# Graph attention on one core: PV in fp32 on 32-column tiles of the array, P^T copied once

## The chip, the cores and the metric

One NeuronCore of a Trainium2 chip runs the whole program; the other cores are idle. The metric is the device time of one execution in microseconds (us), the median over runs. The engines are TensorE (PE; its weight loads are listed apart as PEld), VectorE (DVE), ScalarE (ACT), GpSimd (POOL) and SyncE (SP, here only a queue of DMAs).

## The reference, cut to what matters

The input x is (16, 512, 256): 16 batches of 512 nodes with 256 features, all in fp32. Two graph layers follow each other, each with a residual and a layer norm. The change touches the first.

```python
q, k, v = split_heads(h @ Wq.T + bq), ...          # 8 heads of 32
scores = jnp.einsum('bhqd,bhkd->bhqk', q, k) * scale
scores = jnp.where(mask, -jnp.inf, scores)          # adjacency 512x512, one for all batches
attn = jax.nn.softmax(scores, axis=-1)
out = jnp.einsum('bhqk,bhkd->bhqd', attn, v)        # "PV"
return out @ Wo.T + bo                              # output projection
...
x = _layernorm(x + _L0_gnn_ref(x, adj, ...))
x = _layernorm(x + _L1_gnn_ref(x, adj, ...))
```

The second layer has one head: a linear map to 128 features, additive attention logits with a leaky ReLU, a masked softmax over the 512 nodes, and the product with the mapped features.

## The kernel before, in words

**Steps.** A batch is 16 steps (u = 0 to 15): the half of the 512 query rows is u // 8, the head is u % 8. One step handles 256 query rows of one head, as two tiles s = 0, 1 of 128 rows. The 256 steps of all batches (g = 16 b + u) form one software pipeline. In it TensorE makes the scores of step g + 4 (lines 347 to 355), VectorE adds the mask of g + 3 and finds the row minimum (734 to 740), ScalarE takes the exponential of g + 2 (589 to 593), GpSimd normalises g + 1 (957 to 962), and TensorE transposes the normalised P of g into two banks of PSUM, eight 128x128 transposes (357 to 363). `probs` is a ring of four buffers.

**P^T and PV.** ScalarE casts a transposed tile to fp32r as `pt_hi` (595 to 599), VectorE subtracts that from the tile and writes the rest as `pt_lo` (746 to 750). One step later TensorE multiplies both with V (`pv`, 365 to 377). V is laid out for this by GpSimd (`v_split`, 937 to 955): `v_cols` has, for each head, 128 columns, with V's high part in 32 of them and its low part in the next 32; even heads use the first 64 columns, odd heads the last 64, and the rest are zeros. So one head is 4 key tiles x 2 parts of P = 8 matmuls with 128 stationary columns and 256 moving ones, and two heads in a row add into the same PSUM bank `o_bank`. After every second head ScalarE and VectorE copy the bank out as `ot_hi` and `ot_lo` (`ot_high`, 611; `ot_low`, 752), a block of 128 rows per pair of heads, in which the high-V and low-V parts of a head stand in different rows.

**Output projection.** Because of that, `wo_hi` and `wo_lo` hold each row of Wo's transpose twice. SyncE loads Wo with four DMAs that duplicate its columns (274 to 279), TensorE turns it (433 to 438). `out_projection` (380 to 387) makes, for one tile of 128 rows, 4 blocks x 3 products (high by high, low by high, high by low; lines 327 to 329) = 12 matmuls of 256 columns; both tiles of a half are 24.

**What sets the order.** Each engine's program is written out by hand, one list of "beside" work per engine (448 for TensorE, 644 for ScalarE, 1013 for GpSimd) that says in which step of a batch each part of the next batch's projections and of the previous batch's second layer stands. On TensorE a step is: the eight transposes, PV of the step before, the two score matmuls, then the beside work (556 to 566). ScalarE: both casts of P^T, in even steps `ot_high`, two exponentials, beside work (697 to 709). VectorE: two masks with a reciprocal between, beside work, both subtractions, in even steps `ot_low`. GpSimd: the normalisation, then beside work. Semaphores tie them together; engines run their lists in order. The first two batches, the last one and the drain behind it are written out, the 13 between are a loop on every engine. SyncE loads x and copies Q and K by DMA into a stacked layout (`stack_rows`, 247 to 253), gated on VectorE's low parts of K.

## Time and profile before

| | |
|---|---|
| median of 3 runs | 1067.96 us (1067.5 to 1069.81) |
| profiled execution, first to last instruction | 1066.9 us |
| what lies around that span, median less span | 1.1 us |
| mean granted TensorE clock | 0.980 of 2.4 GHz |
| TensorE matmuls (PE) | 1010.9 us busy, 7572 instructions |
| TensorE weight loads (PEld) | 933.3 us |
| VectorE / ScalarE / GpSimd | 951.6 / 902.2 / 755.9 us |
| DMA queues | 70.43 MB, 26% of 16 engines' time on the queue of SP |

The profile has no time of the profiled execution beside its span; sums below start from the span. "Busy" adds up an engine's instructions. Matmuls are pipelined and their ends are modelled, so a matmul's record is longer than the distance to the next one, and TensorE's rate is read from the distance of starts. A row of the timeline gives start, duration, engine, line and operation, then what is written and what is read; "x8" stands for eight merged records. A row of a group gives the shapes, the count, the busy time, the mean of one in ns, and the engine's idle time ahead of them with what ended it.

### The profile page before, as it was taken

The page shows a single profiled execution, that of the slowest core. Times are in us where ns is not written, and L with a number is a line of the kernel's source. Part 1 is how long each engine was busy: PE and PEld are TensorE (multiplying, and loading weights), DVE is VectorE, ACT ScalarE, POOL GpSimd, SP SyncE. Part 2 cuts the span into 40 slices and gives each one's busy share as a digit, 9 for nine tenths or more (in the row PEclk, how much of TensorE's full clock was granted, in tenths as well). Part 3 has the DMA queues.
Part 4 walks back from the last instruction along what each step waited for, and adds up shares of the span by engine and source line. Part 5 has one row for each costly group of instructions (what it writes and reads, how often), then busy time and mean ns, then how long its engine had stood idle before and what let it go on. Part 6 is the DMA issues. An engine that isn't in the chain of part 4 may idle for free.

```text
span 1066.9 us, 27277 instructions
## 1 busy us (share of the span) xinstructions
PE 1010.9 (95%) x7572; PEld 933.3 (87%) x7572; DVE 951.6 (89%) x2584; ACT 902.2 (85%) x2149; POOL 755.9 (71%) x1215
## 2 busy tenths in 40 slices
PE   5799999999999999999999999999999999999874
PEld 4688999989989999998999999899999989999773
DVE  5699898999989899998989999898999989999843
ACT  3587988979898897989989798998979899897943
POOL 3546678686777877677786767778676776867844
PEclk9699999999999999999999999999999999999986
DMA  8223051502215140231514023151402315041000
GB/s 199 48 57 83 21 120 40 118 22 73 64 39 118 39 114 14 74 73 39 118 39 107 12 77 80 39 118 39 99 20 69 88 39 118 25 104 29 22 14 27
DMA packets 54146, 70.43 MB, mean 66 GB/s; under 512 B 11488, under 2 KB 29280, under 8 KB 54112
## 3 DMA queue, kind: packets, MB, share of 16 engines
q1 hardware_dynamic: 53728, 68.97, 26.0%
q0 software_dynamic: 384, 1.05, 0.4%
q8 instruction: 16, 0.26, 0.1%
q14 instruction: 18, 0.15, 0.0%
HBM read 11.27 MB, written 8.39 MB: 18 GB/s over the span
## 4 chain that ended last, share of the span: by engine, by line
PE 79%; DVE 5%; issue 4%; ACT 4%; SPq 4%; DMA 1%; POOL 1%; ACTq 0%; DVEq 0%; POOLq 0%
PE o_bank L374 20%; PE pt_bank L361 20%; PE s_bank L354 9%; PE m L327 6%; PE m L329 6%; PE m L328 6%; PE m L404 6%; SPq L252 4%; PE m L487 3%; ACT probs L592 3%; PE m L398 2%; PE m L494 1%; PE m L322 1%; DVE pt_lo L749 1%; DVE y L765 1%
## 5 line engine op out<-in xcount | busy, mean ns | idle before, releaser
L961 POOL TENSOR_SCALAR probs<-probs,rden 128x512 f32<-128x512 f32 x512 | 375.9, 747 | 205.3 <-DVE rden L744 199.1
L592 ACT ACTIVATE probs<-probs,row_min 128x512 f32<-128x512 f32 x512 | 371.5, 742 | 11.5 <-DVE row_min L738 11.5
L738 DVE CUSTOM_DVE_ANT_0 probs<-s_bank,mask 128x512 f32<-128x512 f32 x512 | 347.1, 678 | 17.9 <-PE s_bank L354 9.2
L749 DVE TENSOR_TENSOR pt_lo<-pt_bank,pt_hi 128x512 fp32r<-128x512 f32 x512 | 327.4, 679 | 27.6 <-ACT pt_hi L599 27.4
L599 ACT CAST pt_hi<-pt_bank 128x512 fp32r<-128x512 f32 x512 | 282.2, 613 | 80.0 <-PE pt_bank L361 79.8
L361 PE MATMUL pt_bank<-ident,probs 128*128 128x128 f32 x2048 | 281.8, 276 | 18.3 <-DVE pt_lo L749 14.7
L374 PE MATMUL o_bank<-pt_hi,v_cols 128*128 128x256 f32 x1024 | 277.8, 303 | 0.0
L361 PEld LDWEIGHTS pt_bank<-ident,probs 128*128 128x128 f32 x2048 | 229.5, 141 | 51.4 <-POOL probs L961 24.6
L374 PE MATMUL o_bank<-pt_lo,v_cols 128*128 128x256 f32 x1024 | 256.4, 283 | 0.0
L374 PEld LDWEIGHTS o_bank<-pt_hi,v_cols 128*128 128x128 f32 x1024 | 194.4, 190 | 0.0
L374 PEld LDWEIGHTS o_bank<-pt_lo,v_cols 128*128 128x128 f32 x1024 | 194.1, 190 | 0.0
L354 PE MATMUL s_bank<-k_stack,q_stack 96*128 96x512 f32 x512 | 166.0, 405 | 11.2 <-DMA k_stack<-k_hi 10.7
L995 POOL TENSOR_TENSOR edge<-edge,p1t 128x512 f32<-128x512 f32 x64 | 83.6, 1309 | 38.0 <-ACT p1t L608 38.0
L592 ACT ACTIVATION_READ_ACCUMULATOR probs<-probs,row_min 128x1 f32 x512 | 109.1, 213 | 0.0
L354 PEld LDWEIGHTS s_bank<-k_stack,q_stack 96*128 96x128 f32 x512 | 83.0, 191 | 16.2 <-DMA k_stack<-k_hi 7.6
L327 PE MATMUL m<-wo_hi,ot_hi 128*128 128x256 f32 x256 | 73.0, 285 | 0.0
L779 DVE CUSTOM_DVE_ANT_0 edge<-edge,mask 128x512 f32<-128x512 f32 x64 | 60.7, 952 | 13.3 <-POOL edge L995 13.3
L329 PE MATMUL m<-wo_hi,ot_lo 128*128 128x256 f32 x256 | 71.8, 281 | 0.0
L617 ACT CAST ot_hi<-o_bank 128x256 fp32r<-128x256 f32 x128 | 49.5, 387 | 26.4 <-PE o_bank L374 26.3
L328 PE MATMUL m<-wo_lo,ot_hi 128*128 128x256 f32 x256 | 71.6, 280 | 0.0
L404 PEld LDWEIGHTS m<-h,p1t 128*128 128x128 f32 x512 | 63.3, 195 | 3.9 <-ACT p1t L695 2.0
L404 PE MATMUL m<-h,p1t 128*128 128x128 f32 x512 | 64.0, 279 | 1.4 <-ACT p1t L695 1.4
(89 smaller groups left out, 1735.9 us busy)
## 6 DMA issues: line engine op xcount, KB each, us to landing
q_stack<-q_hi SPq DMA_DIRECT2D x128, 128.0 KB, 2.3
k_stack<-k_hi SPq DMA_DIRECT2D x124, 128.0 KB, 2.3
x_in<-in_x_dram SPq DMA_DIRECT2D x16, 512.0 KB, 3.4
q_stack<-q_lo SPq DMA_DIRECT2D x64, 128.0 KB, 2.3
out_dram<-z SPq DMA_DIRECT2D x16, 512.0 KB, 2.9
k_stack<-k_lo SPq DMA_DIRECT2D x60, 128.0 KB, 2.3
probs<-in_adj_dram SPq DMA_DIRECT2D x1, 1024.0 KB, 7.4
p1t<-in_L_gnn_Wo_dram SPq DMA_DIRECT2D x4, 128.0 KB, 6.7
```

What stands on the lines that cost most here:

```text
L327: nc.tensor.matmul(dst, hi_w, hi_x, start=first, stop=False)
L328: nc.tensor.matmul(dst, hi_w, lo_x, start=False, stop=False)
L329: return nc.tensor.matmul(dst, lo_w, hi_x, start=False, stop=last)
L354: nc.tensor.matmul(s_bank[:, s, :], q_stack[:, head, q_tile], k_stack[:, head, :], start=True, stop=True).then_inc(scores_done, 1)
L361: mm = nc.tensor.transpose(pt_bank[:, s, kt, :], probs[:, u % RING, s, kt * P:(kt + 1) * P], ident[:, :])
L374: mm = nc.tensor.matmul(o_bank[:, 0:HALF], v_cols[:, kt, head, :], part[:, u % 2, kt, :], start=(head % 2 == 0 and kt == 0 and part is pt_hi),
L404: mm = nc.tensor.matmul(bank[:, i * P:(i + 1) * P], p1t[:, 2 * half + i, kt * P:(kt + 1) * P], h[:, kt, 0:O1], start=(kt == 0), stop=(kt = ...
L592: nc.scalar.activation(p, p, ACT.Exp, bias=row_min[:, u % RING, s:s + 1], scale=-1.0, accum_out=den[:, u % RING, s:s + 1]).then_inc(exp_do ...
L599: nc.scalar.copy(pt_hi[:, u % 2, :, s * P:(s + 1) * P], pt_bank[:, s, :, :]).then_inc(pt_hi_done, 1)
L738: nc.vector.tensor_tensor_reduce(probs[:, u % RING, s, :], s_bank[:, s, :], mask0[:, 2 * (u // H) + s, :], 1.0, TOP, ALU.add, ALU.min, row ...
L749: nc.vector.tensor_tensor(pt_lo[:, u % 2, :, cols], pt_bank[:, s, :, :], pt_hi[:, u % 2, :, cols].bitcast(F32), ALU.subtract).then_inc(pt_ ...
L961: nc.gpsimd.tensor_scalar(p, p, rden[:, u % RING, s:s + 1], 1.0, ALU.mult, ALU.mult).then_inc(normed, 1)
```

## The change

V is kept as plain fp32 heads (`v_heads`, a copy of `v_new` by GpSimd), and P^T as plain fp32 in a ring of four (`pt`): ScalarE copies tile 0, VectorE tile 1. PV runs in even steps only, for the pair of the two steps before: for each key tile two fp32 matmuls, one per head, each with the head's 32 columns of V as the stationary operand and the 32 rows of `o_bank` that belong to the head as output, at rows 32 x (head % 4). Four heads fill the bank, and `ot_high` and `ot_low` copy it every fourth step. Output blocks are then 2 of 128 rows with nothing twice, so Wo is loaded by one DMA, turned by four transposes, and the projection has 2 blocks x 3 products. The copies into `pt` wait until PV of the step four back has read the slot; the transposes wait for the copy of their bank in the step before; counts of semaphores change with all that. The order of the lists is otherwise as before.

```diff
@@ -90,15 +90,14 @@
         q_stack = sb("q_stack", [3 * DH, H, N], F32R)
         k_stack = sb("k_stack", [3 * DH, H, N], F32R)
         v_new = sb("v_new", [P, T, D])
-        v_cols = sb("v_cols", [P, T, H, P], F32R)
+        v_heads = sb("v_heads", [P, T, D])
         probs = sb("probs", [P, RING, 2, N])
         row_min = sb("row_min", [P, RING, 2])
         den = sb("den", [P, RING, 2])
         rden = sb("rden", [P, RING, 2])
-        pt_hi = sb("pt_hi", [P, 2, T, HALF], F32R)
-        pt_lo = sb("pt_lo", [P, 2, T, HALF], F32R)
-        ot_hi = sb("ot_hi", [P, T, N], F32R)
-        ot_lo = sb("ot_lo", [P, T, N], F32R)
+        pt = sb("pt", [P, RING, T, HALF])
+        ot_hi = sb("ot_hi", [P, C, N], F32R)
+        ot_lo = sb("ot_lo", [P, C, N], F32R)
 
 
         y = sb("y", [P, T, D])
...
@@ -271,12 +268,7 @@
             sp.dma_start(a_rows, a1.rearrange("a o k -> a (o k)").partition_broadcast(P)).then_inc(s_w1, 16)
             sp.dma_start(w1[:, :, 0:O1], W1.rearrange("(c p) o -> p c o", p=P)).then_inc(s_w1, 16)
 
-            wo_cols = wo_rows.rearrange("p c (g k d) -> p c g k d", k=2, d=DH)
-            for copy in range(2):
-                for c in range(C):
-                    sp.dma_start(wo_cols[:, c, :, copy, :],
-                                 Wo[c * P:(c + 1) * P, :].rearrange("p (g d) -> p g d", d=DH)
-                                 ).then_inc(s_wo_rows, 16)
+            sp.dma_start(wo_rows, Wo.rearrange("(c p) i -> p c i", p=P)).then_inc(s_wo_rows, 16)
             sp.dma_start(bias_v[:, :], bv.partition_broadcast(P)).then_inc(s_v_bias, 16)
             sp.dma_start(bias_o[:, :], bo.partition_broadcast(P)).then_inc(s_o_bias, 16)
 
...
@@ -356,33 +348,36 @@
 
             def probs_transposed(g, u, s):
                 wait(pe, normed, 2 * g + s + 1)
-                wait(pe, pt_lo_done, 2 * (g - 1) + s + 1)
+                wait(pe, (pt0_done, pt1_done)[s], g)
                 for kt in range(T):
                     mm = nc.tensor.transpose(pt_bank[:, s, kt, :], probs[:, u % RING, s, kt * P:(kt + 1) * P],
                                              ident[:, :])
                 mm.then_inc(turned, 1)
 
-            def pv(g, u, b):
+            def pv_pair(g, u, b):
                 half, head = divmod(u, H)
-                wait(pe, pt_lo_done, 2 * g + 2)
-                if half == 0 and head % 2 == 0:
-                    wait(pe, v_cols_done, 4 * b + head // 2 + 1)
-                if head % 2 == 0:
-                    wait(pe, ot_lo_done, (U * b + u) // 2 if isinstance(b, int) else b * (U // 2) + u // 2)
+                quad = head // G
+                wait(pe, pt0_done, g + 2)
+                wait(pe, pt1_done, g + 2)
+                if half == 0:
+                    wait(pe, v_heads_done, 4 * b + head // 2 + 1)
+                if head % G == 0:
+                    wait(pe, ot_lo_done, 4 * b + 2 * half + quad)
                 for kt in range(T):
-                    for part in (pt_hi, pt_lo):
-                        mm = nc.tensor.matmul(o_bank[:, 0:HALF], v_cols[:, kt, head, :], part[:, u % 2, kt, :],
-                                              start=(head % 2 == 0 and kt == 0 and part is pt_hi),
-                                              stop=(head % 2 == 1 and kt == T - 1 and part is pt_lo))
+                    for k in range(2):
+                        row = DH * ((head + k) % G)
+                        mm = nc.tensor.matmul(o_bank[row:row + DH, 0:HALF],
+                                              v_heads[:, kt, (head + k) * DH:(head + k + 1) * DH],
+                                              pt[:, (u + k) % RING, kt, :], start=(kt == 0), stop=(kt == T - 1))
                 mm.then_inc(pv_done, 1)
 
 
             def out_projection(half, i):
 
                 rows = slice((2 * half + i) * P, (2 * half + i + 1) * P)
-                for pair in range(T):
-                    mm = three_products(m0[:, i * D:(i + 1) * D], ot_hi[:, pair, rows], ot_lo[:, pair, rows],
-                                        wo_hi[:, pair, :], wo_lo[:, pair, :], pair == 0, pair == T - 1)
+                for c in range(C):
+                    mm = three_products(m0[:, i * D:(i + 1) * D], ot_hi[:, c, rows], ot_lo[:, c, rows],
+                                        wo_hi[:, c, :], wo_lo[:, c, :], c == 0, c == C - 1)
                 if i == 1:
                     mm.then_inc(wo_done, 1)
 
...
@@ -430,11 +425,11 @@
             qk_tile(0, 1, m2)
             pe.wait_ge(qk_lo_done, 1)
             qk_tile(1, 1, m0)
-            pe.wait_ge(s_wo_rows, 16 * 4)
-            for pair in range(T):
+            pe.wait_ge(s_wo_rows, 16)
+            for c in range(C):
                 for o in range(C):
-                    mm = nc.tensor.transpose(wo_turned[:, pair, o * P:(o + 1) * P],
-                                             wo_rows[:, o, pair * P:(pair + 1) * P], ident[:, :])
+                    mm = nc.tensor.transpose(wo_turned[:, c, o * P:(o + 1) * P],
+                                             wo_rows[:, o, c * P:(c + 1) * P], ident[:, :])
             mm.then_inc(w_turned, 1)
             pe.wait_ge(qk_lo_done, 3)
             v_half(0, m1)
...
@@ -558,8 +553,8 @@
                     if has_main:
                         probs_transposed(g, u, 0)
                         probs_transposed(g, u, 1)
-                    if (has_main and u > 0) or (has_prev and u == 0):
-                        pv(g - 1, (u - 1) % U, b if u > 0 else c)
+                    if u % 2 == 0 and ((has_main and u > 0) or (has_prev and u == 0)):
+                        pv_pair(g - 2, (u - 2) % U, b if u > 0 else c)
                     for s in range(2):
                         if has_main and (u + SCORE_LEAD < U or has_next):
                             scores(g + SCORE_LEAD, (u + SCORE_LEAD) % U, b if u + SCORE_LEAD < U else a, s)
...
@@ -592,11 +587,10 @@
                 nc.scalar.activation(p, p, ACT.Exp, bias=row_min[:, u % RING, s:s + 1], scale=-1.0,
                                      accum_out=den[:, u % RING, s:s + 1]).then_inc(exp_done, 1)
 
-            def pt_high(g, u, s):
-                wait(act, turned, 2 * g + s + 1)
-                if s == 0:
-                    wait(act, pv_done, g - 1)
-                nc.scalar.copy(pt_hi[:, u % 2, :, s * P:(s + 1) * P], pt_bank[:, s, :, :]).then_inc(pt_hi_done, 1)
+            def pt_first(b, u):
+                wait(act, turned, 2 * (U * b + u) + 1)
+                wait(act, pv_done, (U // 2) * b + u // 2 - 1)
+                nc.scalar.copy(pt[:, u % RING, :, 0:P], pt_bank[:, 0, :, :]).then_inc(pt0_done, 1)
 
             def edge_parts(c, t):
 
...
@@ -608,13 +602,13 @@
                 nc.scalar.activation(edge_relu[:, t, :], m2[:, :], ACT.Relu, bias=h[:, t, O1 + 1:O1 + 2],
                                      scale=ALPHA - 1.0).then_inc(edges_done, 1)
 
-            def ot_high(b, pair_of_batch):
-
-                half, pair = divmod(pair_of_batch, T)
-                wait(act, pv_done, U * b + 2 * pair_of_batch + 2)
-                if pair == 0:
+            def ot_high(b, quad_of_batch):
+
+                half, quad = divmod(quad_of_batch, C)
+                wait(act, pv_done, (U // 2) * b + 2 * quad_of_batch + 2)
+                if quad == 0:
                     wait(act, wo_done, 2 * (b - 1) + half + 1)
-                nc.scalar.copy(ot_hi[:, pair, half * HALF:(half + 1) * HALF], o_bank[:, 0:HALF]
+                nc.scalar.copy(ot_hi[:, quad, half * HALF:(half + 1) * HALF], o_bank[:, 0:HALF]
                                ).then_inc(ot_hi_done, 1)
 
 
...
@@ -743,17 +736,16 @@
                 wait(dve, exp_done, 2 * g + 2)
                 nc.vector.reciprocal(rden[:, u % RING, :], den[:, u % RING, :]).then_inc(rden_done, 1)
 
-            def pt_low(g, u, s):
-                wait(dve, pt_hi_done, 2 * g + s + 1)
-                cols = slice(s * P, (s + 1) * P)
-                nc.vector.tensor_tensor(pt_lo[:, u % 2, :, cols], pt_bank[:, s, :, :],
-                                        pt_hi[:, u % 2, :, cols].bitcast(F32), ALU.subtract).then_inc(pt_lo_done, 1)
-
-            def ot_low(b, pair_of_batch):
-                half, pair = divmod(pair_of_batch, T)
-                wait(dve, ot_hi_done, 8 * b + pair_of_batch + 1)
+            def pt_second(b, u):
+                wait(dve, turned, 2 * (U * b + u) + 2)
+                wait(dve, pv_done, (U // 2) * b + u // 2 - 1)
+                nc.vector.tensor_copy(pt[:, u % RING, :, P:2 * P], pt_bank[:, 1, :, :]).then_inc(pt1_done, 1)
+
+            def ot_low(b, quad_of_batch):
+                half, quad = divmod(quad_of_batch, C)
+                wait(dve, ot_hi_done, 4 * b + quad_of_batch + 1)
                 cols = slice(half * HALF, (half + 1) * HALF)
-                nc.vector.tensor_tensor(ot_lo[:, pair, cols], o_bank[:, 0:HALF], ot_hi[:, pair, cols].bitcast(F32),
+                nc.vector.tensor_tensor(ot_lo[:, quad, cols], o_bank[:, 0:HALF], ot_hi[:, quad, cols].bitcast(F32),
                                         ALU.subtract).then_inc(ot_lo_done, 1)
 
             def residual(b, half):
...
@@ -927,32 +918,19 @@
             pool.wait_ge(ident_zero, 1)
             nc.gpsimd.affine_select(out=ident[:, :], in_=ident[:, :], compare_op=ALU.not_equal, fill=1.0, base=0,
                                     pattern=[[-1, P]], channel_multiplier=1).then_inc(ident_done, 1)
-            nc.gpsimd.memset(v_cols[:, :, :, :].bitcast(F32), 0.0).then_inc(v_zero, 1)
             pool.wait_ge(qk_hi_done, 4)
             pool.wait_ge(qk_lo_done, 4)
             for g in range(G):
                 stack_rows(nc.gpsimd, g, *K_ROWS, (0, 1), pool_stacked)
-            pool.wait_ge(v_zero, 1)
-
-            def v_split(a, pair):
+
+            def v_keep(a, pair):
 
                 wait(pool, v_new_done, 2 * a + 2)
 
-                wait_apart(pool, pool_passed, pv_done, U * (a - 1) + H + 2 * pair + 2)
-                for par in range(2):
-                    head = 2 * pair + par
-                    src = v_new[:, :, head * DH:(head + 1) * DH]
-                    hi = v_cols[:, :, head, par * 64:par * 64 + DH]
-                    op = nc.gpsimd.tensor_scalar(hi, src, 1.0, 1.0, ALU.mult, ALU.mult)
-                op.then_inc(v_hi_done, 1)
-                wait(pool, v_hi_done, 4 * a + pair + 1)
-                for par in range(2):
-                    head = 2 * pair + par
-                    src = v_new[:, :, head * DH:(head + 1) * DH]
-                    hi = v_cols[:, :, head, par * 64:par * 64 + DH]
-                    lo = v_cols[:, :, head, par * 64 + DH:par * 64 + 2 * DH]
-                    op = nc.gpsimd.tensor_tensor(lo, src, hi.bitcast(F32), ALU.subtract)
-                op.then_inc(v_cols_done, 1)
+                wait_apart(pool, pool_passed, pv_done, (U // 2) * (a - 1) + H // 2 + pair + 1)
+                cols = slice(2 * pair * DH, 2 * (pair + 1) * DH)
+                nc.gpsimd.tensor_scalar(v_heads[:, :, cols], v_new[:, :, cols], 1.0, 1.0, ALU.mult, ALU.mult
+                                        ).then_inc(v_heads_done, 1)
 
             def normalize(g, u):
                 wait_apart(pool, pool_passed, rden_done, g + 1)
```

## Rows read from the trace of the kernel before

**Rows 1.** The page: busy us, share of the span, instructions of each engine.

```profile
PE 1010.9 (95%) x7572; PEld 933.3 (87%) x7572; DVE 951.6 (89%) x2584; ACT 902.2 (85%) x2149; POOL 755.9 (71%) x1215
```

**Rows 2.** The page: the chain that ended last, shares by engine.

```profile
PE 79%; DVE 5%; issue 4%; ACT 4%; SPq 4%; DMA 1%; POOL 1%; ACTq 0%; DVEq 0%; POOLq 0%
```

**Rows 3.** Timeline of TensorE, one step near the middle.

```profile
501.12 1.22 PE L361 MATMUL pt_bank<-ident,probs 128*128 128x128 f32 x8
502.10 0.37 PE L374 MATMUL o_bank<-pt_hi,v_cols 128*128 128x256 f32 x1
...
503.02 0.28 PE L374 MATMUL o_bank<-pt_lo,v_cols 128*128 128x256 f32 x1
503.14 0.64 PE L354 MATMUL s_bank<-k_stack,q_stack 96*128 96x512 f32 x2
503.61 0.40 PE L327 MATMUL m<-xt_hi,qkv_hi 128*128 128x512 f32 x1
```

**Rows 4.** The chain in order of time: start us, us, what.

```profile
527.97 1.78 PE m L404 x16
...
590.55 1.79 PE m L404 x16
```

**Rows 5.** Waits: who waited for whom, us in total, times, longest.

```profile
ACT ot_hi L617 <- PE o_bank L374: 26.3, 82, 3.1
...
PE pt_bank L361 <- DVE pt_lo L749: 14.7, 23, 0.9
```

**Rows 6.** Timeline of the same step with the weight loads.

```profile
502.42 0.28 PE L374 MATMUL o_bank<-pt_hi,v_cols 128*128 128x256 f32 x1
502.42 0.19 PEld L374 LDWEIGHTS o_bank<-pt_lo,v_cols 128*128 128x128 f32 x1
```

**Rows 7.** Timeline of TensorE, the last output projection: its first, what follows it.

```profile
1027.79 0.36 PE L327 MATMUL m<-wo_hi,ot_hi 128*128 128x256 f32 x1
...
1030.68 0.60 PE L392 MATMUL m<-ident,x 128*128 128x128 f32 x4
```

**Rows 8.** Groups by line and shape.

```profile
L749 DVE TENSOR_TENSOR pt_lo<-pt_bank,pt_hi 128x512 fp32r<-128x512 f32 x512 | 327.4, 679 | 27.6 <-ACT pt_hi L599 27.4
L599 ACT CAST pt_hi<-pt_bank 128x512 fp32r<-128x512 f32 x512 | 282.2, 613 | 80.0 <-PE pt_bank L361 79.8
...
L756 DVE TENSOR_TENSOR ot_lo<-o_bank,ot_hi 128x256 fp32r<-128x256 f32 x128 | 52.8, 413 | 0.0
...
L990 POOL TENSOR_SCALAR z<-z,neg_mean,rstd 128x256 f32<-128x256 f32 x64 | 35.1, 555 | 7.1 <-POOL rstd L971 7.1
```

**Rows 9.** The chain in order of time, the start: V's first split and what follows.

```profile
34.93 0.54 POOL v_cols L946 x2
...
37.90 0.69 POOL probs L961
```

**Rows 10.** Timeline of the start: SP's queue, and TensorE's first scores.

```profile
5.40 7.20 SPq L277 DMA_DIRECT2D p1t<-in_L_gnn_Wo_dram  x4
...
16.26 1.39 SPq L252 DMA_DIRECT2D q_stack<-q_hi  x2
...
24.31 1.19 PE L354 MATMUL s_bank<-k_stack,q_stack 96*128 96x512 f32 x2 [5.09 <-DMA k_stack<-k_hi]
```

**Rows 11.** Windows: stretch, us, busy us of PE, PEld, DVE, ACT, POOL, PEclk, DMA.

```profile
24.20:44.70 20.50, 13.75 (x45) 9.89 (x46) 11.02 (x33) 8.80 (x21) 10.29 (x21) 0.50 0.39 88
...
1041.40:1044.80 3.40, 1.16 (x8) 0.97 (x8) 0.00 (x0) 2.15 (x5) 0.23 (x1) 1.00 0.00 0
1044.80:1055.00 10.20, 5.25 (x22) 4.46 (x23) 6.68 (x9) 7.26 (x16) 7.28 (x5) 0.50 0.01 2
```

52 lines of the change are left out of this document (24 added, 28 removed).

## The prediction

> **What bounds the kernel now.** I read the engine shares first [rows 1]: TensorE is busy for 1010.9 of 1066.9 us, and VectorE (89%) and ScalarE (85%) are not far behind, so the shares alone don't settle it. The chain of work that ended last does: 79% of it is TensorE and 5% VectorE [rows 2]. Then one step in the middle, on TensorE's timeline [rows 3]. A step is one head of half a batch (u in the code, 256 of them). Eight transposes of P start at 501.12, the eight PV matmuls at 502.10, two score matmuls at 503.14, and 0.47 us later the work "beside" (here a Q tile). No gap is left between them. The batches repeat exactly: the same line 404 starts at 527.97 and at 590.55, a period of 62.6 us [rows 4]. TensorE waits little for others: the largest such wait in the loop is 14.7 us in 23 places, for the subtraction that makes P^T's low part [rows 5]. So inside the loop time is TensorE's issue time, and 1 us of it per batch is 16 us. The other engines count only where the change makes TensorE wait for them.
>
> **PV.** Before, a head takes eight one-pass (fp32r) matmuls of 256 columns with 128 stationary columns, from 502.10 to 503.14: 1.04 us, or 2.08 for two heads [rows 3]. After, a pair of heads takes 4 x 2 matmuls in fp32 with 32 stationary columns. The trace shows fp32 matmuls at line 404: 8 in the code, 16 instructions in the trace, 1.79 us for 128 columns each [rows 4]. So fp32 is two instructions, 0.112 us each per 128 columns, against 0.12 for a whole fp32r instruction of 256 (the last PV matmul starts at 503.02, the scores at 503.14). For 256 columns I take 0.22 (twice 0.112, less a fixed part of some 5 ns). A pair is then again 16 instructions, each nearly twice as long. All hangs on whether the two heads, which lie on different 32-column strips, run at once; no row of before has a narrow tile. Bounds:
> - They run one after another: 16 x 0.22 = 3.5 us and 0.1 for the change from the transposes, 3.6 in place of 2.08, +1.5 us per pair.
> - They overlap. The order is two instructions of head A, two of head B, and so on. The second of A must wait for the first, the first of B can start with the second of A, and so on: 9 lengths in place of 16. 9 x 0.22 = 2.0, with 0.1 for the change 2.1: no difference. At 0.213 each and no cost for the change it is 1.92, -0.16 per pair; with 0.2 us for a drain ahead and one behind, 2.4, +0.3.
>
> I take the overlap, at 2.1 us, so 0 over 128 pairs, with -20 to +40 us about it. I choose it because the strips share neither weights nor output rows, and because TensorE already keeps two things in flight: the weight load of the next PV matmul starts in the same instant as the matmul before it and is hidden by it [rows 6].
>
> A rule of the Trainium skill speaks against this (TensorE: Matmul & The Clock Gate, Part 3): it says that weight loads overlap running matmuls only when their row groups differ, and here all tiles use all rows. By it the sum would be that of the last rival below. Rows 6 go against it for full tiles: those loads use all rows too. The same part gives 2.38 times for three column tiles, 0.79 of the ideal; an estimate from it for two is 1.6 times, 3.5 / 1.6 = 2.2 us for a pair, and no run here shows it yet.
>
> **Output projection.** ot and Wo shrink from four blocks of 128 rows, half of them duplicates, to two. Per half batch that is 2 tiles x 2 blocks x 3 = 12 matmuls in place of 24. The 24 take from 1027.79 to 1030.68, 2.89 us [rows 7]; 12 less are -1.44 us, over 32 halves -46 us. They are in TensorE's order with nothing beside them, so this is net, as long as TensorE stays the bound. This is the surest term.
>
> **Copies of P^T.** Before, ScalarE casts both tiles (613 ns, 282.2 us in all) and VectorE subtracts both (679 ns, 327.4 us) [rows 8]. After, each copies one: ScalarE some 0.61 and VectorE between 0.61 and 0.68 (the two nearest rows). That takes 141 us from ScalarE and about 165 from VectorE; ot's high and low parts are half as many, -26 on VectorE (half of 52.8 [rows 8]) and about the same on ScalarE. VectorE falls to some 760 us, ScalarE to 735. On TensorE's path I price this at zero, since TensorE hardly waits for them now; at most the 14.7 us of rows 5 come back.
>
> What it adds: in every fourth step ScalarE and then VectorE wait for the end of the PV pair before they copy ot, and behind those copies are queued ScalarE's next two exponentials and VectorE's next two masks. The pair ends 2.1 us after the transposes rather than 1.04, so both stand some 1 us longer, four times per batch. The masks release the score matmuls one step on. In steps with 1 us or more of beside-work TensorE is still busy; at step 4 only four transposes lie beside, and I count 0.5 us, 8 us over 16 batches (0 to 20). ScalarE already waits 26.3 us there [rows 5]. With ot's copies delayed, the next pair that uses the bank comes two steps later, so it isn't held.
>
> **V.** GpSimd copies 128x256 once (555 ns for that shape [rows 8]) in place of two copies and two subtractions. In the loop it is hidden: GpSimd has 29% idle. At the start it is on the chain: two pairs take from 34.93 to 37.90, 2.97 us, ahead of the second normalisation [rows 9]; after, 1.1. -1.9 us. The memset of v_cols goes, hidden under GpSimd's wait for K.
>
> **Wo's load.** One DMA in place of four; the four hold SP's queue for 7.20 us from 5.40 [rows 10]. Behind them come only two bias loads; the first stacking DMA is issued at 16.26, when K's low part is done, not when the queue is free. Four transposes of Wo go too, ahead of TensorE's wait of 5.09 us for the stacked K [rows 10]. 0, at most -1. At the end the last pair costs 1 us more than the last head did, and the projection 1.4 less: 0.
>
> **Sum.** 1066.9 (the span; the median of runs, 1067.96, is 1.1 more, which I add at the end) + 0 - 46 + 8 - 2 = 1027, +1 = 1028. Half of the 14.7 us come back: 1020 in round figures.
>
> **Rivals.**
> 1. The strips don't overlap (or the instructions don't go to strips at all and run as full tiles, which is the same price). +1.5 x 128 = +192, -48: 1067.96 + 144 = 1212. For it: no row shows two matmuls streaming at once; consecutive starts in rows 3 are a full length apart. Against: those all use the whole array. The point that decides: the pair must stay under 2.08 + 48/128 = 2.45 us, so three quarters of the possible overlap are needed, (3.6 - 2.45) / (3.6 - 2.1). Chance 0.27.
> 2. The clock. The trace has TensorE at 0.50 (1.2 GHz) from 24.2 to 44.7, after an idle stretch, although it was busy for 13.75 of 20.5 us; and near the end it falls to 0.50 at 1044.8 after a stretch with 1.16 us of matmuls in 3.4 [rows 11]. If narrow tiles keep the clock up less than wide ones, it falls where beside-work is thin, steps 3 and 4: 2.0 and 4.0 us of TensorE per batch (transposes 0.98, the pair in even steps, scores 0.47, 0.5 beside) that take twice as long, +96, 1116; with steps 1 and 2, 6.3 us more with half a projection each, 1217. Against: the clock stays at 1.00 through all of the loop now. Chance 0.09.
> 3. The overlap is there, and the saving is given back: drains at both ends of each pair (+40), or steps of unequal length: without beside-work an odd one is 1.45 us, an even one 3.55; beside-work is 62.6/16 - 2.49 = 1.4 now and 1.25 after, so an odd step has 2.7 us against ScalarE's 735/256 = 2.9, and at a wait of 0.25 in each of 128 odd steps it is +32. 1028 + 40 = 1068 with one of the two. Chance 0.08.
>
> 4. The weight loads of narrow tiles aren't hidden, and the strips don't overlap either: each of 16 matmuls then waits for its load. With the 0.19 us of rows 6 for a full load, a quarter of it for 32 columns, that is 16 x 0.05 = 0.8 us per pair on top of rival 1, 1212 + 102 = 1314. Against: rows 6, where every load is hidden. Chance 0.04. This is what the Trainium skill's rule on row groups, above, would make of it.
>
> By another rule of the Trainium skill (TensorEngine Tiling (Array Packing), Key Properties) a change of tiling drains the engine, which is the first half of rival 3; no run here shows it.
>
> **How the numbers follow.** Forecast 0.52, rival 1 0.27, rival 2 0.09, rival 3 0.08, the unhidden loads 0.04. The forecast's own range is 990 (shorter matmuls, no new waits) to 1055. For 8 in 10 the range must take in rival 1 and most of rival 2: 990 to 1222. It leaves out the unhidden loads and the edges. Faster by over 0.2% (2 us, which is what a measurement of this kernel can tell from none): the forecast 0.52 and a third of rival 3, 0.55. Within: 0.03. Slower: 0.42.
>
> **What would show it.** On TensorE's timeline 16 instructions of a pair in some 2.0 us (right) or 3.5 (rival 1); 12 projection matmuls in 1.45 us; the period of line 404's successor near 60 us (71 under rival 1); the granted clock at 1.00 throughout the loop (rival 2 if not); VectorE near 760 and ScalarE near 735 us busy; the wait of ot's copy for PV larger than 26 us. The forecast is wrong if starts of neighbouring strips lie 0.2 us apart.

## The result, and the profile after

The changed kernel takes 1056.6 us (median of 4 runs, 1055.12 to 1059.15); the kernel before took 1067.73 us beside it (1066.95 to 1069.81). The ratio is 0.9895, with an interval from 0.9877 to 0.9913: 11 us less, where I had forecast 47.

The busy times first, in the changed kernel's page, against [rows 1]:

```profile
PE 983.1 (93%) x7184; PEld 756.5 (72%) x7184; DVE 785.6 (74%) x2264; ACT 759.3 (72%) x1829; POOL 683.7 (65%) x1022
```

VectorE fell by 166 us and ScalarE by 143, each some 25 less than forecast. TensorE is now idle for 73 of 1056.1 us, against 56 before. Its share of the chain fell from 79% [rows 2]:

```profile
PE 71%; DVE 9%; issue 9%; SPq 4%; ACT 3%; DMA 2%; POOL 1%; DVEq 1%; ACTq 0%; POOLq 0%
```

So TensorE has less work and waits more. One even and one odd step on its timeline (start, length, engine, line, operation, out<-in, tile, count) show the work:

```profile
503.67 1.04 PE L353 MATMUL pt_bank<-ident,probs 128*128 128x128 f32 x8
504.64 1.92 PE L369 MATMUL o_bank<-pt,v_heads 128*32 128x256 f32 x16
506.49 0.73 PE L346 MATMUL s_bank<-k_stack,q_stack 96*128 96x512 f32 x2
507.06 0.28 PE L319 MATMUL m<-qkv_hi,xt_hi 128*128 128x256 f32 x1
...
508.48 1.04 PE L353 MATMUL pt_bank<-ident,probs 128*128 128x128 f32 x8
509.27 0.71 PE L346 MATMUL s_bank<-k_stack,q_stack 96*128 96x512 f32 x2
509.82 0.28 PE L319 MATMUL m<-qkv_hi,xt_hi 128*128 128x256 f32 x1
```

The two strips do run at once: from the first PV instruction (504.64) to the scores (506.49) is 1.85 us for a pair, against 2.08 for two heads before [rows 3]. Yet that isn't the whole price. The kernel before has in a step where nothing waits:

```profile
510.11 1.03 PE L361 MATMUL pt_bank<-ident,probs 128*128 128x128 f32 x8
510.90 0.37 PE L374 MATMUL o_bank<-pt_hi,v_cols 128*128 128x256 f32 x1
...
511.94 0.64 PE L354 MATMUL s_bank<-k_stack,q_stack 96*128 96x512 f32 x2
512.42 0.28 PE L327 MATMUL m<-qkv_hi,xt_hi 128*128 128x256 f32 x1
```

From the first transpose to the work beside it, that is 0.79 + 1.04 + 0.47 (rounded) = 2.31 us, 4.62 for two steps. After, the even step takes 0.97 + 1.85 + 0.57 = 3.39 and the odd one 0.79 + 0.55 = 1.34: 4.73. The 0.23 us won within the pair are lost around it, and 0.11 more. Its first instruction stands 0.18 us later behind the transposes (0.97 against 0.79), and each set of scores lasts 0.08 to 0.10 us longer. The weight loads show a part of that ("PEld", the last column is the idle time ahead):

```profile
505.96 0.60 PE L369 MATMUL o_bank<-pt,v_heads 128*32 128x256 f32 x4
506.49 0.30 PEld L346 LDWEIGHTS s_bank<-k_stack,q_stack 96*128 96x128 f32 x2 [0.41 <-issue]
```

The load for the scores starts in the instant in which their matmul starts (506.49), and not while the strips still stream. In the kernel before it starts 0.11 us ahead of its matmul (511.83 and 511.94).

The waits (engine and line that waited, for whom, us in all, times, longest), against [rows 5]:

```profile
ACT ot_hi L611 <- PE o_bank L369: 87.2, 49, 3.4
...
PE s_bank L346 <- DVE row_min L731: 13.7, 21, 0.8
...
PE pt_bank L353 <- DVE pt L742: 9.1, 26, 0.9
```

ot's copies wait for PV 87.2 us instead of 26.3, and a new wait of TensorE has come: for the minima that the mask hands on. Step 5 has it:

```profile
543.10 0.74 PE L346 MATMUL s_bank<-k_stack,q_stack 96*128 96x512 f32 x2
...
543.30 0.37 ACT L611 CAST ot_hi<-o_bank 128x256 fp32r<-128x256 f32 x1 [2.32 <-PE o_bank L369]
...
543.70 0.42 DVE L748 TENSOR_TENSOR ot_lo<-o_bank,ot_hi 128x256 fp32r<-128x256 f32 x1 [1.28 <-ACT ot_hi L611]
...
545.37 0.69 DVE L731 CUSTOM_DVE_ANT_0 probs<-s_bank,mask 128x512 f32<-128x512 f32 x1
...
546.13 0.50 PE L346 MATMUL s_bank<-k_stack,q_stack 96*128 96x512 f32 x1 [0.74 <-DVE row_min L731]
```

ScalarE stands 2.32 us at ot until step 4's pair is done, VectorE 1.28 us behind it, then the masks come late, and TensorE stands 0.74 us before the second score matmul.

Where the time went, by pairs of steps (from the first transpose of a step to that of the next, medians over the batches, us). The projection's matmuls lie in steps 1, 2, 12 and 13.

| steps | before | after | difference | after, ot later (below) |
|---|---|---|---|---|
| 0, 1 | 7.78 | 7.22 | -0.56 | 7.21 |
| 2, 3 | 7.33 | 6.64 | -0.69 | 6.62 |
| 4, 5 | 7.28 | 8.65 | +1.37 | 7.76 |
| 6, 7 | 7.78 | 8.38 | +0.60 | 8.38 |
| 8, 9 | 9.22 | 8.91 | -0.31 | 8.91 |
| 10, 11 | 7.44 | 7.57 | +0.13 | 7.57 |
| 12, 13 | 8.31 | 7.02 | -1.29 | 7.02 |
| 14, 15 | 7.45 | 7.50 | +0.05 | 7.78 |

Steps 10 and 11 have no projection, and no wait of size: +0.13 is the strips' own price per pair. Steps 12 and 13 lose a whole half projection: -1.44 + 0.15 = -1.29. Steps 4 to 7 lose 1.97 us. The sum is -0.70 us per batch, -11 over 16.

### The profile page after: what moved, and what is told of

The parts are those of the page before. It is cut to its first block, busy times and chain, and to the rows that moved or that the text cites. A ratio compares the mean times of both kernels' runs of the same rounds, so it can differ in the third digit from the quotient of the medians.

```text
span 1056.1 us, 25829 instructions
## 1 busy us (share of the span) xinstructions
PE 983.1 (93%) x7184; PEld 756.5 (72%) x7184; DVE 785.6 (74%) x2264; ACT 759.3 (72%) x1829; POOL 683.7 (65%) x1022
## 4 chain that ended last, share of the span: by engine, by line
PE 71%; DVE 9%; issue 9%; SPq 4%; ACT 3%; DMA 2%; POOL 1%; DVEq 1%; ACTq 0%; POOLq 0%
PE o_bank L369 22%; PE pt_bank L353 15%; PE s_bank L346 10%; PE m L319 5%; PE m L321 4%; PE m L320 4%; SPq L249 4%; PE m L399 3%; PE m L482 3%; PE m L393 2%; DVE pt L742 2%; ACT probs L587 2%; DVE probs L731 2%; PE m L489 1%; DMA k_stack<-k_hi 1%
## 5 line engine op out<-in xcount | busy, mean ns | idle before, releaser
L587 ACT ACTIVATE probs<-probs,row_min 128x512 f32<-128x512 f32 x512 | 367.9, 727 | 13.7 <-DVE row_min L731 13.7
L369 PE MATMUL o_bank<-pt,v_heads 128*32 128x256 f32 x2048 | 246.7, 383 | 0.0
L593 ACT COPY pt<-pt_bank 128x512 f32<-128x512 f32 x256 | 151.6, 592 | 110.3 <-PE pt_bank L353 109.6
L346 PE MATMUL s_bank<-k_stack,q_stack 96*128 96x512 f32 x512 | 194.4, 454 | 28.7 <-DMA k_stack<-k_hi 15.1
L742 DVE COPY pt<-pt_bank 128x512 f32<-128x512 f32 x256 | 175.2, 684 | 11.2 <-PE pt_bank L353 10.7
L369 PEld LDWEIGHTS o_bank<-pt,v_heads 128*32 128x32 f32 x2048 | 108.3, 110 | 98.4 <-issue 22.0
L611 ACT CAST ot_hi<-o_bank 128x256 fp32r<-128x256 f32 x64 | 23.9, 373 | 88.0 <-PE o_bank L369 87.2
L737 DVE RECIPROCAL rden<-den 128x2 f32<-128x2 f32 x256 | 41.6, 163 | 52.3 <-ACT probs L587 50.3
L771 DVE CUSTOM_DVE_ANT_0 edge<-edge,mask 128x512 f32<-128x512 f32 x64 | 53.7, 842 | 13.7 <-POOL edge L973 13.7
L748 DVE TENSOR_TENSOR ot_lo<-o_bank,ot_hi 128x256 fp32r<-128x256 f32 x64 | 27.0, 422 | 43.6 <-ACT ot_hi L611 43.6
L319 PE MATMUL m<-xt_hi,qkv_hi 128*128 128x512 f32 x128 | 52.2, 408 | 3.5 <-DVE xt_lo L711 3.5
L321 PE MATMUL m<-xt_hi,qkv_lo 128*128 128x512 f32 x128 | 50.5, 395 | 0.0
L320 PE MATMUL m<-xt_lo,qkv_hi 128*128 128x512 f32 x128 | 50.4, 393 | 0.0
```

Of the source, the lines that this page charges most:

```text
L319: nc.tensor.matmul(dst, hi_w, hi_x, start=first, stop=False)
L320: nc.tensor.matmul(dst, hi_w, lo_x, start=False, stop=False)
L321: return nc.tensor.matmul(dst, lo_w, hi_x, start=False, stop=last)
L346: nc.tensor.matmul(s_bank[:, s, :], q_stack[:, head, q_tile], k_stack[:, head, :], start=True, stop=True).then_inc(scores_done, 1)
L369: mm = nc.tensor.matmul(o_bank[row:row + DH, 0:HALF], v_heads[:, kt, (head + k) * DH:(head + k + 1) * DH], pt[:, (u + k) % RING, kt, :], s ...
L587: nc.scalar.activation(p, p, ACT.Exp, bias=row_min[:, u % RING, s:s + 1], scale=-1.0, accum_out=den[:, u % RING, s:s + 1]).then_inc(exp_do ...
```

## The experiments

**Do the strips overlap, and what does the change to them cost?** First the loops of a pair swapped, so that one head's tiles come behind the other's:

```diff
-                for kt in range(T):
-                    for k in range(2):
+                for k in range(2):
+                    for kt in range(T):
```

> The changed kernel with the two heads of a pair one after the other (all four key tiles of the first head, then of the second) instead of in turn, nothing else. If the time rests on two strips running at once, the pair takes 16 instructions of some 0.216 us instead of 8 slots, 3.5 us instead of 1.85, +1.6 us x 128 = +205, less at most 35 us of waits that are then hidden: 1225 to 1265 us. If the starts in the trace only look paired, or TensorE takes the strips out of order, 1050 to 1070 us.

It took 1164.6 us, ratio 1.0902 [1.0881, 1.0924]. Neither number came:

```profile
542.97 2.81 PE L369 MATMUL o_bank<-pt,v_heads 128*32 128x256 f32 x16
545.71 0.50 PE L346 MATMUL s_bank<-k_stack,q_stack 96*128 96x512 f32 x1
```

A pair takes 2.74 us from its start to the scores, 12 lengths of 0.216 and a rest. In turn it takes 8 (1.85 us), and with no overlap it would take 16. A pair is 0.89 us longer. Four lengths more in 128 pairs are 4 x 0.216 x 128 = 111 us, which is the loss (108). The starts come in pairs in the middle third: TensorE starts the second head's first instruction (543.864) with the first head's fifth (543.858), while three of the first head's are still to come. So the order in turn is what the full overlap hangs on, and rival 1 is out.

Then the changed kernel with ot later (below), its pair cut in two around the scores, one more change of tiling there and back:

```diff
-                        pv_pair(g - 2, (u - 2) % U, b if u > 0 else c)
+                        pv_pair(g - 2, (u - 2) % U, b if u > 0 else c, (0, 1), False)
...
+                        pv_pair(g - 2, (u - 2) % U, b if u > 0 else c, (2, 3), True)
                     beside(u)
```

> The kernel with ot copied one step later (1043 us), and each PV pair cut in two: key tiles 0 and 1 ahead of the step's score matmuls, 2 and 3 behind them. The same matmuls, but TensorE changes between strips and full tiles twice as often. If a change there and back costs the 0.3 us that the timeline shows (0.09 ahead, 0.1 behind, 0.1 for a weight load that isn't hidden), +38 us, 1081 us (1068 to 1090). If it costs nothing, 1038 to 1050 us.

1072.55 us, ratio 1.0027 [1.0017, 1.0037], in the range given for a real price; against the same kernel uncut (1043.09) that is +29.5, or 0.23 us per cut on average.

```profile
548.67 1.06 PE L369 MATMUL o_bank<-pt,v_heads 128*32 128x256 f32 x8
549.65 0.74 PE L346 MATMUL s_bank<-k_stack,q_stack 96*128 96x512 f32 x2
550.32 1.06 PE L369 MATMUL o_bank<-pt,v_heads 128*32 128x256 f32 x8
```

Half a pair takes 0.98 us to the scores, where half of 1.85 would be 0.93, and the scores take 0.67 us, where they take 0.55 to 0.57 in the changed kernel. In the even steps in which nothing waits (6, 8, 10 and 12) the cut makes the step 0.27 to 0.34 us longer: that is TensorE's own price for going to the strips and back. In steps 3 to 5 and 15 a part of it goes into waits that were there anyway, so 0.23 us are left. It also agrees with the rule that a change of tiling drains the engine, which the prediction named (the Trainium skill, TensorEngine Tiling (Array Packing), Key Properties); that rule gives no price, and no run shows whether the time is a drain. The other rule, that weight loads overlap only with other row groups (the Trainium skill, TensorE: Matmul & The Clock Gate, Part 3), is contradicted: the strips use all rows, and the loads, 110 ns each, lie under the matmuls: 8 lengths of 0.216 already fill 1.73 us of the pair's 1.85, so there is no room for 16 loads between them.

```profile
L369 PEld LDWEIGHTS o_bank<-pt,v_heads 128*32 128x32 f32 x2048 | 108.3, 110 | 98.4 <-issue 22.0 <-ACT pt L593 0.5
```

**ot's copies.** They wait for a pair that now ends later. The kernel with them one step on:

```diff
-                    if has_main and u % G == 0 and u > 0:
+                    if has_main and u % G == 1 and u > 1:
                         ot_high(b, u // G - 1)
```

and the same for ot_low.

> The changed kernel with the copies of ot (high part on ScalarE, low part on VectorE) one step later, in odd steps, when PV of the bank has long ended; the copies of the last four heads of a batch stay. Theory A (part of the saving went into the wait of both engines for the end of PV): the 0.9 us that TensorE waits at step 5 for the mask goes, 14 us over 16 batches, 1042 us (1035 to 1048), and ot's wait for PV falls from 87 us to under 40. Theory B (the price is the change between strips and full tiles on TensorE, waits only move): 1052 to 1058 us.

1043.09 us, ratio 0.9765 [0.9746, 0.9785], 13.5 less than the changed kernel.

```profile
ACT ot_hi L611 <- PE o_bank L369: 28.0, 16, 3.4
```

ot's wait is back at the size of [rows 5]. By the table above steps 4 and 5 gain 0.89 us, and steps 14 and 15 lose 0.28: 0.6 per batch, 10 us over 16; the rest of the 13.5 lies in the first batches. This part of the miss is settled. The other way to end the pair sooner, PV ahead of the step's transposes:

```diff
+                    if u % 2 == 0 and ((has_main and u > 0) or (has_prev and u == 0)):
+                        pv_pair(g - 2, (u - 2) % U, b if u > 0 else c)
                     if has_main:
...
-                    if u % 2 == 0 and ((has_main and u > 0) or (has_prev and u == 0)):
-                        pv_pair(g - 2, (u - 2) % U, b if u > 0 else c)
```

> The changed kernel with the PV pair ahead of the transposes of its step instead of behind them. Theory A (waits for the end of PV): ScalarE and VectorE reach ot's copies with PV ended already, so the wait at step 5 goes, -14 us, 1035 to 1046. Theory B (the change from strips to full fp32r tiles costs 0.2 us per pair because the scores' weight load isn't hidden): the scores then follow the transposes as in odd steps, but the transposes take over the unhidden load, so -0 to -10 from this. Against both: PV now waits for VectorE's copy of the step before, +10 to +30 us, 1065 to 1085.

1098.43 us, ratio 1.0292 [1.0267, 1.0317]: 42 us worse, by the mechanism of the last sentence above, but beyond its range.

```profile
PE o_bank L369 <- DVE pt L742: 36.4, 28, 1.6
```

The pair needs P^T of the step just before, and the transposes that used to stand between gave the copies their time. Now TensorE waits 36.4 us for VectorE's copy, and its own transposes, which everybody else needs, stand behind that wait.

**The projection.** Its two blocks done twice, which brings back the old number of matmuls (the second pass starts the sum anew, so the output stays the same):

```diff
-                for c in range(C):
+                for c in (0, 1, 0, 1):
```

> The changed kernel with every output projection computed twice into the same place (24 instead of 12 matmuls per half, the second pass starts the sum anew). If the projection's saving is net, the twelve come back in full: 32 halves x 12 x 0.12 us = +46 us, 1102 us (1095 to 1106). If half of it only went into TensorE's waits beside it, +15 to +30, 1071 to 1087 us.

1082.12 us, ratio 1.0131 [1.0114, 1.0148]: +25.5 us of the 46, the second of the two answers. Steps 12 and 13 take 0.70 us longer each, as they should. Steps 1 and 2 take 0.69 and 0.37 longer, but steps 3 and 4 give back 0.41 and 0.09: TensorE waits there in the changed kernel, and work put in ahead of these waits fills them. Read backwards, matmuls removed from steps 1 and 2 are net only as long as no wait behind them grows.

**Who is late in steps 2 to 5?** TensorE's waits in steps 2 and 4 (0.3 and 0.6 us per batch) end with VectorE's copy of P^T, the last entry of VectorE's step; one of 0.3 us between steps 3 and 4 ends with GpSimd's normalisation. Six runs changed the work there. With ot later, ScalarE copies the second tile too in steps 1 and 3:

```diff
+                        if u in (1, 3):
+                            wait(act, turned, 2 * (U * b + u) + 2)
+                            nc.scalar.copy(pt[:, u % RING, :, P:2 * P], pt_bank[:, 1, :, :]).then_inc(pt1_done, 1)
...
-                    if has_main:
+                    if has_main and u not in (1, 3):
                         pt_second(b, u)
```

> The kernel with ot copied one step later (1043 us), and in steps 1 and 3 of each batch the second tile of P^T copied by ScalarE too, which takes 2 x 0.69 us from VectorE in the stretch of steps 0 to 4, where it also has the second layer's left output, the residual and the moments. Theory A: VectorE has become the bound of that stretch, and TensorE's waits at steps 2, 3 and 4 (0.3 to 0.6 us each) are waits for it: up to 1.2 us per batch come back, 1024 us (1018 to 1033). Rival: ScalarE's later exponentials take over as the last to come, 1038 to 1050 us.

1038.36 us, ratio 0.9714 [0.9689, 0.974], 4.7 less than without, at the edge of the rival's range. But what takes over is not ScalarE:

```profile
525.92 1.10 POOL L971 TENSOR_SCALAR z<-z,neg_mean,rstd 128x256 f32<-128x256 f32 x2 [0.22 <-POOL rstd L952]
...
527.11 1.37 POOL L942 TENSOR_SCALAR probs<-probs,rden 128x512 f32<-128x512 f32 x2
...
527.86 0.33 PE L353 MATMUL pt_bank<-ident,probs 128*128 128x128 f32 x1 [0.63 <-POOL probs L942]
```

The transposes now wait for GpSimd's normalisation, behind its layer norm (z). How near GpSimd is to the path was tried by one more addition of a bias on it in step 0 (1.29 us), in the changed kernel and in the kernel before:

```diff
+                if half == 0:
+                    wait(pool, spare_done, b)
+                    nc.gpsimd.tensor_tensor(spare[:, :, :], x_in[:, rows, :],
...
```

> The changed kernel with one more addition of x and Wo's bias on GpSimd in step 0 of each batch (1.29 us, into a buffer that nobody reads). If GpSimd, 65% busy over the whole span, is near its bound in steps 0 to 4 (normalisation of P, two halves of a layer norm and one of the other layer's), more than half of it shows: +10 to +20 us, 1066 to 1077. If its idle time covers it, 1054 to 1060 us.

> The kernel before with the same extra addition on GpSimd. If steps 0 to 4 were near GpSimd's and VectorE's bound already, so that TensorE's saving in them had nowhere to go, +8 to +20 us, 1076 to 1088. If TensorE alone set the time there, 1066 to 1071 us.

The changed kernel took 1057.22 us (0.9896 [0.988, 0.9913], no difference), the kernel before 1074.65 (1.0058 [1.0041, 1.0075]), +6.0, or 0.37 of 1.29 us per batch, between the two ranges. So the changed kernel covers the addition in step 0 in full, and the kernel before only in part. Three more moves, each onto the kernel with ot later: the bias additions from GpSimd to VectorE, with ScalarE copying both tiles in steps 0 to 3; VectorE's copy ahead of the work beside it in every step; and, with the copies of the run above (steps 1 and 3), a layer norm on GpSimd two steps later.

```diff
+                        if u in (2, 4):
+                            add_bo(b, u // 2 - 1)
```

> The kernel with ot copied one step later and, in steps 0 to 3, both tiles of P^T copied by ScalarE; the additions of x and Wo's bias move from GpSimd (1.29 us each) to VectorE in steps 2 and 4. If steps 0 to 4 are bound by VectorE first and GpSimd behind it, TensorE's own 17.0 us for them come within reach (18.35 before the shift): -1.0 us per batch, 1027 us (1018 to 1034). If only VectorE's copy mattered, 1036 to 1043.

```diff
-                    beside(u)
                     if has_main:
                         pt_second(b, u)
+                    beside(u)
```

> The kernel with ot copied one step later, and VectorE's copy of P^T's second tile ahead of its beside work instead of behind it; no work is moved between engines. If it is the place of that copy in VectorE's list (behind the second layer's output in steps 0 and 1, behind residual and moments in step 3) that holds up the transposes of steps 2 and 4, their waits of 0.3 and 0.6 us go, -14 us from 1043, 1029 us (1022 to 1036). If VectorE's load as such binds, the masks and reciprocals that now come later hold up the next step, 1038 to 1048.

```diff
-                "x_bo0": 0, "v2": 0, "norm0": 1, "late_norm0": 2, "norm1": 3, "x_bo1": 4,
+                "x_bo0": 0, "v2": 0, "norm0": 1, "late_norm0": 4, "norm1": 3, "x_bo1": 4,
```

> The kernel with ot later and the second tile of P^T copied by ScalarE in steps 1 and 3 (1038 us), and on GpSimd the second layer's norm of the first half moved from step 2 to step 4; no work is added or taken away. With VectorE's copy out of the way the chain of steps 0 to 3 runs through GpSimd, whose normalisations of P stand behind a layer norm in each of steps 1, 2 and 3. If that is the next to bind, -0.5 to -1 us per batch, 1026 us (1021 to 1031). If the reciprocals that GpSimd waits for come no earlier, 1035 to 1041.

They took 1053.01 us (0.9857 [0.9839, 0.9874]), 1089.98 (1.0193 [1.0173, 1.0213]) and 1063.26 (0.9947 [0.993, 0.9964]): all worse than the 1043.09 or 1038.36 that they started from, and none in a range that I gave. The first made two moves at once, which were not taken apart. With the copy ahead, steps 2 and 4 fell to 4.10 and 4.11 us as expected, but VectorE then waits for the transposes with its other work queued behind:

```profile
DVE pt L742 <- PE pt_bank L353: 140.0, 170, 3.1
...
PE m L319 <- DVE xt_lo L711: 22.7, 15, 1.5
```

and steps 3, 7, 9 and 15 grew by 0.45 to 1.3 us each. With the norm later, step 3 fell from 2.56 to 1.78 us and step 5 rose from 3.32 to 5.24:

```profile
549.51 1.65 PE L353 MATMUL pt_bank<-ident,probs 128*128 128x128 f32 x8 [1.66 <-POOL probs L942]
```

Each move brings one engine's result forward and makes another's late. Whether another order of these lists would do better is open.

**Four heads at once.** If two strips share their time, four should too, with half the changes of tiling. P^T gets eight buffers, GpSimd's third copy of V moves from step 0 to step 2, and every fourth step runs four heads in turn (with ot later):

```diff
-                    for k in range(2):
+                    for k in range(G):
...
-                    if u % 2 == 0 and ((has_main and u > 0) or (has_prev and u == 0)):
-                        pv_pair(g - 2, (u - 2) % U, b if u > 0 else c)
+                    if u % G == 0 and ((has_main and u > 0) or (has_prev and u == 0)):
+                        pv_quad(g - G, (u - G) % U, b if u > 0 else c)
```

> PV for four heads at once, every fourth step, on four strips: P^T's ring has eight buffers, ot copied one step later, GpSimd's third copy of V at step 2. If four strips run at once, four heads take the 8 slots that two take now, and TensorE loses some 2.1 us per four heads, 8.6 us of 61.4 per batch: 905 us if nothing else binds; with VectorE at some 50 us per batch and its waits, 941 us (910 to 1000). If only two strips run at once, 16 slots, one change less per four heads: 1020 to 1040 us.

1033.57 us, ratio 0.9669 [0.9641, 0.9697]. The number lies in the range that I gave to two strips alone; the rows show that all four run at once.

```profile
555.41 1.93 PE L368 MATMUL o_bank<-pt,v_heads 128*32 128x256 f32 x32
557.28 0.73 PE L346 MATMUL s_bank<-k_stack,q_stack 96*128 96x512 f32 x2
...
564.40 0.72 PE L346 MATMUL s_bank<-k_stack,q_stack 96*128 96x512 f32 x2 [1.64 <-DMA k_stack<-k_hi]
```

Thirty-two instructions take 1.87 us to the scores, where sixteen took 1.85. The page shows what that frees:

```profile
PE 892.5 (87%) x7184; PEld 716.1 (70%) x7184; DVE 783.4 (76%) x2264; ACT 755.8 (73%) x1829; POOL 683.7 (66%) x1022
```

TensorE loses 89 us of work against two strips with ot later (981.4), but the time falls by 9.5 only: TensorE's share of the chain is down to 38%. The largest of its new waits is for the stacked K, 63.7 us in 37 places (1.64 in the row at 564.40), against 15.1 in 7 in the changed kernel. The next is for GpSimd's normalisation, 31.7 us in 17 places against 4.4: 2.1 us ahead of step 4 of each batch. A third loss, the clock, comes behind that wait in most batches (last section). SP's queue issues these DMAs, 24 per batch, four times this:

```profile
550.79 1.26 SPq L249 DMA_DIRECT2D q_stack<-q_hi  x2
552.09 0.60 SPq L249 DMA_DIRECT2D q_stack<-q_lo  x1
552.73 0.60 SPq L249 DMA_DIRECT2D k_stack<-k_hi  x1
553.38 0.60 SPq L249 DMA_DIRECT2D k_stack<-k_lo  x1
554.02 0.60 SPq L249 DMA_DIRECT2D k_stack<-k_hi  x1
```

It issues almost without a pause for some 15.8 us of a batch (550.79 to 566.55), just as the heads that need them come up. Four more versions put the earlier moves onto four strips: the bias additions on VectorE with all copies of steps 0 to 3 on ScalarE; VectorE's copy ahead; this and six of the 24 DMAs on GpSimd's queue; and ScalarE's two copies, the later norm and the two queues, without the copy ahead. Their edits are those shown; the queue's is

```diff
                 stack_rows(sp, g, *Q_ROWS, (0, 1, 2), stacked)
-                stack_rows(sp, g, *K_ROWS, (0, 1, 2), stacked)
+                if g < 2:
+                    stack_rows(sp, g, *K_ROWS, (0, 1, 2), stacked)
```

> Four strips at once with the same relief of VectorE and GpSimd in steps 0 to 4. Those steps take 20.0 us there; with VectorE and GpSimd relieved some 18, -1.5 to -2 us per batch, 1005 us (995 to 1018); the waits of the scores for the stacking DMAs in steps 12 to 15 stay. If these DMAs alone set the time, 1028 to 1036.

> Four strips at once (1033.6 us) with the same order on VectorE. If the order holds up steps 2 to 4 there too, -10 to -20 us, 1014 to 1024 us. If the stacking DMAs, whose 24 issues take SyncE's queue 15.4 us per batch, set the time of the batch, 1028 to 1036.

> As the four strips with VectorE's copy ahead, and six of the 24 stacking DMAs per batch issued by GpSimd's queue (steps 11 and 12) instead of SyncE's. If the scores of steps 14 and 15 wait for SyncE's queue, those waits of 1.6 and 1.5 us per batch go, -30 to -50 us from the kernel before it in this list, 970 to 995 us. If it is the transfers themselves, no change.

> Four strips at once (1033.6 us) with VectorE's copy in its old place, ScalarE's second copy in steps 1 and 3, the norm on GpSimd at step 4, and six of the 24 stacking DMAs per batch on GpSimd's queue. If its waits are those of steps 2 to 4 and of the scores for the stacked K in steps 14 and 15 (3 us per batch), 985 us (970 to 1005). If GpSimd, which now issues DMAs too, holds the normalisation up instead, 1015 to 1035.

In this order: 1049.05 us (0.9824 [0.979, 0.9857]), 1072.23 (1.0039 [1.0024, 1.0054]), 1060.95 (0.9916 [0.9901, 0.9932]) and 1022.74 (0.9566 [0.955, 0.9582]). The first three are in none of their ranges, the last is in its second one. Moving additions and the copy ahead lose here as they did with two strips. The second queue gains 11 us, where 30 to 50 were expected: steps 14 and 15 fell by 0.23 and 1.58 us, step 13 rose by 1.00. TensorE's waits for the stacked K fell from 61.3 to 32.0 us, but 19.6 for the stacked Q came. The last version is the best: 46 us below the kernel before, 34 below the changed one. What TensorE waits for then:

```profile
PE s_bank L353 <- DMA k_stack<-k_hi: 37.7, 21, 5.6
...
PE pt_bank L360 <- POOL probs L948: 26.1, 18, 1.6
...
PE s_bank L353 <- DMA q_stack<-q_lo: 17.1, 13, 1.6
```

The stacked K and Q still, for 54.8 us together where K alone took 63.7, and GpSimd. The later norm, which lost with two strips, is part of it, and step 5 again takes 5.22 us, where four strips without the move took 3.26; what it does here by itself was not run.

## Why the prediction was right and wrong

**The direction was right, and so was the overlap.** The strips run at once; in the loop the clock stays at 1.00 (2.4 GHz) in the stretch from 100 to 1000 us, with one 0.96 ahead of it:

```profile
60.00:100.00 40.00, 37.36 (x258) 26.86 (x256) 28.12 (x75) 24.71 (x61) 17.42 (x29) 0.96 0.35 80
100.00:1000.00 900.00, 868.91 (x6473) 671.45 (x6470) 699.00 (x2023) 683.74 (x1655) 615.18 (x912) 1.00 0.26 66
```

So rivals 1 and 2 did not come, nor the unhidden loads of rival 4. Of rival 3 the second half, odd steps too short for ScalarE, didn't come either: odd steps with only six projection matmuls beside take 2.05 us (steps 1 and 13), and all of TensorE's waits for ScalarE are some 9 us in seven places, none of them once per batch.

**The step that failed first is "I take the overlap, at 2.1 us, so 0 over 128 pairs".** The length of an instruction was right (0.216 against 0.22), and 8 lengths were needed rather than 9. But I set the pair against 2.08 us from PV's start to the scores, and put the change at 0.1. The first transpose to the work beside is the stretch that counts, and there the pair of steps is 0.11 us longer in the two timelines shown, 0.13 to 0.15 in steps 10 to 13 of the table: 128 x 0.15 = +19 us. It lies in the +40 of the bounds, and it is the first half of rival 3, which had a part of its 0.08. The run with the pair cut in two shows the cause: some 0.3 us of TensorE's time for going to the strips and back, where I had 0.1. That the miss isn't larger is in part luck: one length fewer than counted makes up for 0.22 us of what the changes cost. The step in [rows 3] from which I took the work of a step is also not free of waits: its transposes take 0.98 us, where those at 510.11 take 0.79.

**The second is ot's wait: "I count 0.5 us, 8 us over 16 batches (0 to 20)".** The place was right (ScalarE and VectorE behind the pair, then the masks, then the scores a step on), the size 13.5 us net. The mask was so late that step 5's second score matmul stood for 0.74 us.

**The third is "Half of the 14.7 us come back".** Nothing came back. TensorE still waits for the copy of P^T (9.1 us, and with the masks' 13.7 more than before). VectorE has 166 us less to do in all, but in steps 1 and 3 the copy stands at the end of its list, and the list there didn't get shorter by enough. The moves that took work from it gained 4.7 us at best.

**The projection's size was right**, -1.44 us per half: steps 12 and 13 show -1.29 with the strips' +0.15, steps 0 to 3 -1.25 with twice +0.15. But "net, as long as TensorE stays the bound", said of the surest term, failed in steps 1 and 2, where the doubled projection cost only 0.56 us of 1.40 per batch (0.69 + 0.37 - 0.41 - 0.09): TensorE isn't the bound in the steps behind them, and the matmuls put back returned 25.5 of the 46 us.

**The sum in the loop.** A batch takes 62.59 us before and 61.88 after. The projection takes away 24 matmuls of 0.12 us, 2.88; the strips add 0.11 to 0.15 for each of 8 pairs, 0.9 to 1.2. The rest, some 1.2 us, is waiting. Take from each step's length its own work (3.39 or 1.34 us, 2.31 before, and the work beside at its spacing), and TensorE waits 1.9 us per batch before (steps 3 to 5, 8, 9 and 15) and 3.0 after (2 to 5, 7 and 15). Of the 1.2 us more, 0.9 are ot's. The 0.5 us of step 7 are new, and no run tried them: TensorE stands for VectorE's low part of the next batch's x.

```profile
555.14 0.50 PE L319 MATMUL m<-xt_hi,qkv_hi 128*128 128x512 f32 x1 [0.23 <-DVE xt_lo L711]
```

In this one place an odd step was too short for another engine, VectorE and not ScalarE. Over 16 batches that is -46 us for the projection, 14 to 19 for the strips and 19 for the waits; with -2 for V at the start it is -10 to -15 in all, against -11 measured. What the first batches and the end add was not taken apart.

The small terms: `v_heads` is 408 ns where I took 555, and the second normalisation starts at 35.73 us, 2.2 earlier than before. VectorE's and ScalarE's copies take 684 and 592 ns, as the nearest rows gave within some 20 ns:

```profile
L742 DVE COPY pt<-pt_bank 128x512 f32<-128x512 f32 x256 | 175.2, 684 | 11.2 <-PE pt_bank L353 10.7
...
L593 ACT COPY pt<-pt_bank 128x512 f32<-128x512 f32 x256 | 151.6, 592 | 110.3 <-PE pt_bank L353 109.6
```

## What to carry to other kernels

Narrow column tiles ran at once here when their matmuls were issued in turn, so put as many strips into one visit as there are: the visit cost some 0.3 us of TensorE's time, and four strips took no longer than two. Cost such a burst from the work ahead of it to the work behind it, not from its own first to its last instruction, and move whatever waits for its end a step on when the burst grows. Before a saving on the bounding engine is counted as net, look for waits behind it in the same stretch: doubling the work there, as with the projection, shows how much they would swallow.
